# Subtractions of split q and k moved to TensorE, masks to GpSimd, and new orders of work, in a one-block vision kernel

**Profiler page.** One profiled execution on the slowest core, in us unless ns is written; L12 is line 12 of the kernel. 1 busy time (PEld: TensorE's weight loads), 2 busy tenths in 40 slices (PEclk: granted clock), 3 DMA queues, 4 the chain that ended last, 5 costly groups with the idle time before them and its releaser, 6 DMA issues.

```text
span 619.1 us, 12761 instructions
## 1 busy us (share of the span) xinstructions
PE 501.6 (81%) x4600; PEld 417.4 (67%) x4600; DVE 487.7 (79%) x1661; ACT 301.9 (49%) x628; POOL 198.4 (32%) x294
## 2 busy tenths in 40 slices
PE   0055869999999999999999999999999999794910
PEld 0043637978796869787878787878787878582800
DVE  7658288979998899889987998799878787644197
ACT  1231426465656555555555655555565555352233
POOL 7572550074107410733074207330610101000034
PEclk9995769999999999999999999999999999897775
DMA  6331414042404330333133212421131211111025
GB/s 266 116 110 26 121 52 104 2 114 76 121 2 108 82 95 28 95 96 92 31 85 106 75 48 67 107 73 33 52 87 51 55 55 50 70 24 47 0 97 174
DMA packets 46476, 47.85 MB, mean 77 GB/s; under 512 B 5328, under 2 KB 42832, under 8 KB 46160
## 3 DMA queue, kind: packets, MB, share of 16 engines
q1 hardware_dynamic: 39504, 40.77, 23.5%
q10 hardware_dynamic: 6912, 6.29, 3.6%
HBM read 11.13 MB, written 6.29 MB: 28 GB/s over the span
## 4 chain that ended last, share of the span: by engine, by line
PE 59%; DVE 27%; issue 7%; ACT 4%; DMA 1%; ACTq 1%; DVEq 1%; POOL 0%; POOLq 0%
PE stage L975 37%; DVE row_max L888 7%; PE s L1072 5%; PE s L1100 5%; PE pv L1119 4%; PE s L1097 4%; PE stage L969 3%; PE s L1069 2%; DVE xt_lo L870 2%; DVE s L896 2%; DVE row_inv L913 1%; DVE xo L928 1%; DVE tok_t L415 1%; DVE tok_x L415 1%; ACT xn L499 1%
## 5 line engine op out<-in xcount | busy, mean ns | idle before, releaser
L753 ACT ACTIVATE probs<-s 128x512 f32<-128x512 f32 x192 | 108.9, 600 | 63.4 <-PE s L1100 61.3
L975 PE MATMUL stage<-xt_hi,w_hi 128*128 128x256 f32 x320 | 98.2, 307 | 9.1 <-DVE xt_lo L870 6.3
L484 POOL TENSOR_TENSOR ln<-mv,eps 128x2 f32<-128x2 f32 x32 | 11.2, 352 | 282.6 <-DVE mv L478 282.6
L975 PE MATMUL stage<-xt_hi,w_lo 128*128 128x256 f32 x320 | 93.1, 291 | 0.0
L975 PE MATMUL stage<-xt_lo,w_hi 128*128 128x256 f32 x320 | 92.9, 290 | 0.0
L888 DVE TENSOR_REDUCE row_max<-s 128x2 f32<-128x512 f32 x128 | 83.1, 685 | 11.0 <-PE s L1072 10.0
L1072 PE MATMUL s<-k_stack,q_stack 96*128 96x256 bf16 (+1 forms) x512 | 74.4, 256 | 11.3 <-DMA k_stack<-k_parts 6.3
L724 ACT ACTIVATE gate<-stage,gate_b 128x256 f32<-128x256 f32 x96 | 40.3, 472 | 80.1 <-PE stage L975 80.1
L896 DVE CUSTOM_DVE_ANT_0 s<-s,mask_qk 128x128 f32<-128x128 f32 x256 | 65.5, 326 | 13.5 <-issue 13.4
L975 PEld LDWEIGHTS stage<-xt_hi,w_hi 128*128 128x128 f32 x320 | 63.8, 199 | 13.3 <-issue 10.2
L1100 PE MATMUL s<-q_stack,k_stack 98*128 98x256 bf16 (+1 forms) x512 | 72.6, 247 | 0.0
(11 more groups left out here) (128 smaller groups left out, 1203.1 us busy)
## 6 DMA issues: line engine op xcount, KB each, us to landing
q_stack<-q_parts SPq DMA_DIRECT2D x96, 128.0 KB, 2.9
k_stack<-k_parts SPq DMA_DIRECT2D x48, 128.0 KB, 2.6
k_stack<-k_parts ACTq DMA_DIRECT2D x48, 128.0 KB, 3.2
tok_x<-x_in SPq DMA_DIRECT2D x8, 512.0 KB, 3.3
hidden<-tok_x SPq DMA_DIRECT2D x64, 64.0 KB, 2.1
out<-xo SPq DMA_DIRECT2D x16, 256.0 KB, 2.1
spill<-hidden SPq DMA_DIRECT2D x8, 256.0 KB, 3.1
q_stack<-spill SPq DMA_DIRECT2D x2, 1024.0 KB, 5.6
```

Source lines behind the costliest of these rows:

```text
L753: act.activation(probs[:, n % PROB_RING, :], s2[:, n % 2, :], ACT.Exp, scale=SCALE)\
L975: last = pe.matmul(dst, lhs, rhs, start=(n == 0), stop=(n == len(terms) - 1))
```

**Old kernel.**

- median of 3: 619.32 us (618.68 to 621.39)
- the profiled execution: 621.09 us, span of its trace 619.1 us
- TensorE busy / weight load: 501.6 us (81%) / 417.4 us
- VectorE busy: 487.7 us (79%)
- ScalarE busy: 301.9 us (49%)
- GpSimd busy: 198.4 us (32%)
- chain that ended last: PE 59%, DVE 27%, issue 7%, ACT 4%

**Computes.**

```python
h = wavelet(x)              # 3 Haar levels, bands weighted by a sigmoid and softmaxes of learned dots
z = layernorm(h)            # 256 tokens of 256 features, 16 images
q, k, v = z @ Wq.T, z @ Wk.T, z @ Wv.T          # 16 heads of 16
h = h + softmax(causal(q @ k.T / 4)) @ v @ Wo.T
z = layernorm(h)
for t in range(16):         # c: state, 256 tokens x 256
    f, i = sigmoid(z[t] @ wf.T + c @ uf.T + bf), sigmoid(z[t] @ wi.T + c @ ui.T + bi)
    g = tanh(z[t] @ wc.T + c @ uc.T + bc)
    c = f * c + i * g
out = h + tanh(z @ wo.T + c @ uo.T + bo)
```

**Modification.**

- The rests of q and k (the value less its first part, then less its second) are made in the PSUM bank itself by a bfloat16 matmul of a negative identity with the part; ScalarE makes all three parts. Before, VectorE subtracted.
- The causal mask of the transposed scores is no longer added by a matmul ahead of them; GpSimd puts zeros into the exponentials, and PV waits for that.
- The row sums of both halves of the heads go into one tile, with one reciprocal an image.
- The two transposed inputs (of the front and of the back) have a pair of buffers each.
- Each engine has lists of its own for the first four slots and for the last, and the loop's list between.
- At the start the wavelet goes ahead of the state's set-up on VectorE, and of the weight splits on GpSimd; some splits move into the first slots; the first images are moved on two queues.
- At the end images 8 to 15 get their residual from VectorE; the residual of images 0 to 7 is stored to the output early and GpSimd's DMA adds the tanh to it. The loops are unrolled.

```diff
+def minus_part(slot, job, n):
+    parts, ready, done = ...
+    wait(pe, ready[n - 1], slot, lambda t: t + 1)
+    pe.matmul(bank(job), minus_ident_b[:, :], parts[:, n - 1].rearrange("p m t -> p (m t)"), start=False,
+              stop=True, skip_group_check=True).then_inc(done[n - 1], 1)
...
 # ScalarE
-act.copy(q_parts[:, 1], q_rest[:, :].rearrange("p (m t) -> p m t", m=2)).then_inc(q2_ready, 1)
+act.copy(q_parts[:, 1], bank("Q").rearrange("p (m t) -> p m t", m=2)).then_inc(q2_ready, 1)
+act.copy(q_parts[:, 2], bank("Q").rearrange("p (m t) -> p m t", m=2)).then_inc(stage_emptied[JOB_BANK["Q"]], 1)
...
 # VectorE
-dve.tensor_tensor(q_rest[:, :], bank("Q"), q_parts[:, 0]..., ALU.subtract).then_inc(stage_emptied[JOB_BANK["Q"]], 1)
-dve.tensor_tensor(q_parts[:, 2]..., q_rest[:, :], q_parts[:, 1]..., ALU.subtract).then_inc(q3_ready, 1)
...
 # exp_scores, TensorE
-pe.matmul(by_head[:, :, 0:P], ident_b[:, :], mask_kq[:, :].unsqueeze(1).to_broadcast([P, len(heads), P]),
-          start=True, stop=False, skip_group_check=True)
...
 # GpSimd
+elif name == "MASK" and slot.middle:
+    heads, queries = (2, S) if n % 3 < 2 else (4, P)
+    own_keys = probs[:, n % PROB_RING, :].rearrange("p (h q) -> p h q", q=queries)[:, :, 0:P]
+    wait(pool, probs_ready, slot, lambda t: S2_BANKS * (t - 1) + n + 1)
+    pool.affine_select(out=own_keys, in_=own_keys, compare_op=ALU.is_ge, fill=0.0, base=0,
+                       pattern=[[0, heads], [1, P]], channel_multiplier=-1).then_inc(probs_masked, 1)
...
 # times_v, TensorE
-wait(pe, probs_ready, slot, lambda t: S2_BANKS * (t - 1) + 3 * (g + 1))
+wait(pe, probs_masked, slot, lambda t: S2_BANKS * (t - 1) + 3 * (g + 1))
...
 # VectorE, once an image
+elif name == "NORM" and slot.middle:
+    dve.reciprocal(row_sum[:, :], row_sum[:, :]).then_inc(inv_ready, 1)
...
 # buffers
-xt = [sb("xt_hi", [P, KT, S], F32R), sb("xt_lo", [P, KT, S], F32R)]
+xt1, xt2 = ([sb(f"xt{which}_hi", [P, KT, S], F32R), sb(f"xt{which}_lo", [P, KT, S], F32R)] for which in (1, 2))
...
 # the list of TensorE in the repeating part
-PE_ORDER = """K' S2_0' S2_1' WO' S2_2' S2_3' V' S2_4' S2_5' PV_0' S2_6' S2_7' PV_1' XT2' S2_8' S1_0' S2_9' SUM' S1_1' F'
-    S1_2' S1_3' I' S2_10' S1_4' S1_5' S2_11' G' S1_6' S1_7' X' S1_8' PV_2' S1_9' XT1 S1_10' S1_11' PV_3' MT
-    Q""".split()
+PE_ORDER = """S1_4' I' S1_5' S2_10' S1_6' S2_11' X' S1_7' S1_8' PV_2' S1_9' XT1 S1_10' S1_11' PV_3' Q K QR_1 MT KR_1 G'
+    S2_0 QR_2 S2_1 KR_2 WO S2_2 S2_3 V S2_4 S2_5 PV_0 S1_0 SUM S2_6 S2_7 S1_1 XT2 PV_1 S1_2 S2_8 S2_9 S1_3 F""".split()
...
 # the end, GpSimd
+pool.wait_ge(spilled, 16 * RING)
+for k in range(RING):
+    pool.wait_ge(tanh_ready, k + 1)
+    pool.dma_start(rows_of(k), xo[:, k * IMG:(k + 1) * IMG].rearrange("p (i c) -> p i c", i=TILES),
+                   accum_op=ALU.add).then_inc(accumulated, 16)
```

More of the change, by code:

```diff
@@ L101, with program, steps @@
 SLOTS = IMAGES + 2
+FIRST_BODIES, LAST_BODY = 4, 15
+ORDERS = {"PE": (PE_FIRST, PE_ORDER, PE_LAST), "ACT": (ACT_FIRST, ACT_ORDER, ACT_LAST),
+          "DVE": (DVE_FIRST, DVE_ORDER, DVE_LAST), "POOL": (POOL_FIRST, POOL_ORDER, POOL_LAST),
+          "SP": (SP_FIRST, SP_ORDER, SP_LAST)}
+def program(engine):
+    first, every, last = ORDERS[engine]
+    bodies = range(FIRST_BODIES if first else 0, LAST_BODY if last else SLOTS + 1)
+    steps = [tuple(step.split(".")) for step in first]
+    steps += [(step.rstrip(LATE), t - step.endswith(LATE)) for t in bodies for step in every]
+    return [(step, int(t)) for step, t in steps + [tuple(step.split(".")) for step in last]]
+def steps(engine):
+    for step, t in program(engine):
+        name, _, n = step.partition("_")
+        yield name, int(n or 0), Slot(t)
 def runs(t, job):
@@ L115, in job_number @@
     n = 1 if bank == JOB_BANK["SUM"] else 0
[L116 to L122, removed]
+    for job, t in program("PE"):
+        if job in JOB_BANK and JOB_BANK[job] == bank:
+            if (t, job) == (of_slot, of_job):
+                return n
+            n += runs(t, job)
     return n
@@ L127, in jobs_before, with __init__ @@
     return job_number(JOB_BANK[job], t, job)
-def body_and_place(step):
-    place = [name.rstrip(LATE) for name in SP_ORDER].index(step)
-    return int(SP_ORDER[place].endswith(LATE)), place
 def spills_before(t):
-    (spill_late, spill_at), (pair_late, pair_at) = body_and_place("SPILL"), body_and_place("PAIR")
-    return t + pair_late - spill_late - (spill_at > pair_at) - 1
+    order = program("SP")
+    return sum(step == "SPILL" and 0 <= of - 2 < RING for step, of in order[:order.index(("PAIR", t))])
 class Slot:
[L145 to L153, removed]
+    def __init__(self, t):
+        self.t, self.par = t, t % 2
+        self.front = 0 <= t < IMAGES
+        self.middle = 1 <= t <= IMAGES
+        self.back = 2 <= t < SLOTS
+        self.pair = t >= 0 and t // 2 + 1 < PAIRS
+        self.next_front = 0 <= t < IMAGES - 1
     def has(self, job):
@@ L160, in has, with build @@
         return self.front if job in FRONT else self.back
[L162 to L167, removed]
     def at(self, count):
-        if self.k is None:
-            return count(self.t)
-        return self.k * (count(self.t + 2) - count(self.t)) + count(self.t)
+        return count(self.t)
 def wait(eng, sem, slot, count):
[L178 to L189, removed]
+    if count(slot.t) > 0:
+        eng.wait_ge(sem, count(slot.t))
+def build(nc, x, weights, tok_w, tok_b, col_b, bo, halves, out):
     ctx = ExitStack()
@@ L526, in stack_part, with rows_of @@
                                   parts[:, part].rearrange("p m t -> p (m t)")).then_inc(done, 16)
+        def rows_of(image):
+            return out[bass.ds(image, 1)].rearrange("o (i p) c -> p (o i) c", p=P)
         @block.sync
@@ L540, in _ @@
             sp.wait_ge(tok_step, TOK_STEPS)
-            move_hidden(sp, 0)
+            for i in range(2):
+                move_hidden(sp, 0, [i], [0])
             for i in range(2):
@@ L544, in _ @@
             sp.dma_start(tok_x[:, :], x[1]).then_inc(tok_in, 16)
[L546 to L550, removed]
+            for name, n, slot in steps("SP"):
+                if name == "PIX" and slot.pair and slot.par == 0 and slot.t > 0:
                     for i in range(2):
                         wait(sp, hidden_in[i], slot, lambda t: HIDDEN_DMAS * (t // 2 + 1))
[L553 to L578, removed]
@@ L597, in _ @@
-            sp.wait_ge(stored, 16 * IMAGES)
+                    sp.dma_start(tok_x[:, :], x[slot.t // 2 + 1]).then_inc(tok_in, 16)
+                if name == "MT" and slot.middle:
+                    wait(sp, mt_emptied, slot, lambda t: t)
+                    sp.dma_start(q_stack[QK_ROWS:S2_ROWS, 1 - slot.par].rearrange("r h t -> r (h t)"),
+                                 max_rows[:, :]).then_inc(max_stacked, 16)
+                if name == "P" and slot.front:
+                    part = n
+                    if part < 2:
+                        wait(sp, (q1_ready, q2_ready)[part], slot, lambda t: t + 1)
+                    else:
+                        emptied(sp, slot, "Q")
+                    stack_part(sp, slot, q_stacked, q_parts, q_stack, Q_BLOCKS, part)
+                    if part == 0:
+                        wait(sp, k1_ready, slot, lambda t: t + 1)
+                        stack_part(sp, slot, k_stacked, k_parts, k_stack, K_BLOCKS, part)
@@ new lines, in _ @@
+                if name == "SPILL" and slot.back and slot.t - 2 < RING:
+                    emptied(sp, slot, "WO")
+                    sp.dma_start(rows_of(slot.at(lambda t: t - 2)),
+                                 residual(slot, 2).rearrange("p (i c) -> p i c", i=TILES)).then_inc(spilled, 16)
+                if name == "PAIR" and slot.pair and slot.par == 1:
+                    if slot.t + 1 >= RING:
+                        wait(sp, spilled, slot, lambda t: 16 * spills_before(t))
+                    tok_wait(sp, slot, TOK_STEPS)
+                    move_hidden(sp, slot.at(lambda t: t + 1))
@@ L600, in _ @@
+            for k in range(RING, IMAGES):
+                sp.wait_ge(summed, k - RING + 1)
+                sp.dma_start(rows_of(k), xo[:, k * IMG:(k + 1) * IMG].rearrange("p (i c) -> p i c", i=TILES))\
+                  .then_inc(stored, 16)
+            sp.wait_ge(stored, 16 * (IMAGES - RING))
+            sp.wait_ge(accumulated, 16 * RING)
         @block.gpsimd
@@ L628, in _ @@
             pool.wait_ge(ffn_in, 16)
-            tok_wait(pool, FIRST_PAIR, TOK_STEPS)
-            split_weights(WF, UF)
             ln_rstd(pool, BEFORE_FIRST, 0)
-            split_weights(UF, len(SPLIT))
-            def slot_pool(now):
-                for name, n, slot in now.steps(POOL_ORDER):
-                    if name == "FWD" and slot.pair and slot.par == 0:
-                        if n == 0:
-                            wait(pool, tok_in, slot, lambda t: 16 * (t // 2 + 2))
-                        tok_forward(pool, slot, [n])
```

(180 more changed lines are left out.)

429 lines of the change are left out of this document (183 added, 246 removed).

**After the run.** Faster: a run takes 6.9% less time than it did.

The changed kernel takes 577.24 us (median of 4, 575.98 to 577.82), the one before 619.0 us in the same comparison: a ratio of 0.9306, 95% interval 0.9284 to 0.9329. The span of the profiled execution falls from 619.1 to 575.6 us, by 43.5.

What follows compares the result with a forecast made beforehand. TensorE was taken to set the pace, VectorE following closely. From 619 us, 39 in the repeating part, 8 at the start and 7 at the end came off: 565 us, likely between 545 and 597; chance of faster 0.87.

Steps and rivals of the forecast that it cites:

- TensorE's work, 0.9 us less an image: Repeating part: twelve mask matmuls out (about 1.7 us an image), four 512-column subtractions in (0.85 us), net 0.9 us less.
- TensorE's stalls, 1.7 us less an image: Repeating part: with VectorE below the pace and a second transposed-input buffer, TensorE loses 1.7 us of waiting an image.
- The steady term: Repeating part: 2.6 us less an image, 0.9 of TensorE work and 1.7 of waiting, over 15 images 39 us.
- VectorE, 3.9 us less an image: Repeating part: VectorE loses four subtractions (about 0.67 us each) and one 1.75 us reciprocal, gains an addition of about 0.5.
- The masks on GpSimd: Repeating part: twelve masks add an estimated 9.6 us an image to GpSimd's 11.6; 21 of 33 us fits.
- the rival with exposed masks: Masks behind GpSimd's wavelet cost 3.6 us an image, PSUM subtractions perhaps 2 more: near 636 us; chance of slower 0.09.
- The start, 8 us: First 62 us, holding 18 us of TensorE work: an earlier first normalisation and order give perhaps 8 us.
- The end, 7 us: Last 39 us: 24 VectorE additions at 0.66 us, without GpSimd beside them and without loops, give some 7 us.

Runs made afterwards that it cites:

- the moved wait: Changed kernel with the last two pieces of VectorE's wavelet dots put behind the second normalisation's shift and the state's low part in the loop's list: 594.23 us.

**Why the prediction was right, and what was wrong inside it.**

**The main cause.** The change saves 42 us (619.0 to 577.24), and mostly not in the repeating part. Cut at the same pieces of work, the span falls by 43.5 us: 14.4 up to the first output projection, 8.75 over the ten images in the middle, 16.6 in the last slots, 4.0 behind the final state's term; the two slots between the first stretch and the middle lose 0.4. The main cause is that TensorE waits less while the pipeline fills and empties: it is idle 41.9 us instead of 53.8 up to the first output projection and 9.0 instead of 17.5 in the last slots. Its granted clock there is higher as well, 0.90 instead of 0.83 and 0.98 instead of 0.91, so its matmuls take less time. The lists of their own for the first and last slots are the largest single part: with the loop's lists in the first four slots the kernel took 587.81 us, with the loop's lists to the end 589.98, so 10.6 and 12.7 us. With each, most of the idle time came back at the end concerned (49.9 us at the start, 17.9 in the last slots), and the period in the middle stayed at 30.5 us. The sum, 23.3 us, is an estimate, since the two were not taken out together. That the time came inside the range is in good part luck: a steady gain sized three times too large stood against two ends of which the larger part was not counted.

**TensorE's work, 0.9 us less an image: right.** Twelve mask matmuls out, four subtractions in: the busy time fell from 29.91 to 29.03 us, by 0.88.

**TensorE's stalls, 1.7 us less an image: this step failed.** The prediction had two images in 66 us, 62.98 of them busy, and took 1.7 us of waiting off each. Even by that row only 1.5 us an image were idle. Two images took 62.8; 66 was the length of a window drawn through the trace, not the distance between two like instructions. TensorE's recorded idle time was 1.46 us an image, less than the fall that was forecast, and it fell only to 1.35. The steady term, 39 us, measured 8.75 over ten images; at the same 0.87 us each fifteen would give 13.

**Why the stalls stayed.** The old waits, for the negated maxima (2.4 us in four images) and the transposed input's low part (1.3), are gone from the list. In their place TensorE waits for the second normalisation (2.1, where it had been 0.3), the stacking of q (1.5) and the rests of k through PSUM (0.9). With the mask matmul put back on TensorE, GpSimd's masks kept, the period rose by only 0.46 us for about 1.7 us of matmuls, and the idle time fell to 0.52 an image: these matmuls run largely in time in which TensorE would wait anyway, so taking them out gave less than their length.

**VectorE, 3.9 us less an image: mis-sized, and part given back to GpSimd.** Its busy time fell from 27.85 to 25.28, by 2.57. About 1.05 of the rest is two small steps that now meet GpSimd's wavelet: the negated maxima went from 220 to 729 ns in the mean, and the addition of sums takes 962 in the mean, where it took 420 with GpSimd out of its way. In all 16 images of the changed kernel the first of them took 180 to 183 ns nine times and 512 to 1280 ns seven times. One meeting, VectorE and then GpSimd in the changed kernel's timelines (start, length):

```profile
293.65 1.28 DVE L857 TENSOR_SCALAR neg_max_parts<-row_max 128x32 bf16<-128x32 f32 x1
294.96 0.19 DVE L860 SCALAR_TENSOR_TENSOR neg_max_parts<-row_max,neg_max_parts 128x32 bf16<-128x32 f32 x1
295.07 1.51 DVE L928 TENSOR_TENSOR second_sum<-second_sum 128x256 f32<-128x256 f32 x1
```

```profile
292.35 2.54 POOL L437 TENSOR_TENSOR tok_t<-tok_c 128x512 f32<-128x512 f32 x2
294.97 2.76 POOL L442 TENSOR_TENSOR tok_x<-tok_t 128x512 f32<-128x512 f32 x2
```

The first step of VectorE ends at 294.93, when GpSimd's pair ends (294.89); the third at 296.58, some 0.2 us behind the middle of the next pair (296.35). Each waits until a GpSimd instruction ends. The Trainium skill's page "SBUF — State Buffer", section "Terms", describes the port pair that the two share as an exclusive lock held for a full instruction, the loser blocked; these rows agree. VectorE's time is not free even so: 3.8 us an image put back onto it, as two reductions of constants, made 604.76 us and a period of 32.4 us, longer than before the change; one of them, 1.9 us, made 587.78 us and 31.2. But these prices hold the clock too: with both, TensorE was idle 0.9 us an image more than in the changed kernel and needed 1.0 us more for its matmuls, at a granted clock of 0.96 instead of 0.99.

**The masks on GpSimd: no loss, as the sum had it.** 9.6 us an image were estimated and 6.4 measured; TensorE's list of waits shows none for them, so the rival with exposed masks did not come about. The q and k subtractions through PSUM, put at up to 2 us an image in that rival, show 0.9 us of waiting in four images. Its time of 636 us is also not the sum of its terms: 3.6 and 2 us an image over 15 images on top of 565 us make 649.

**The start, 8 us: right in kind, too small.** Up to the first transposed input 4.9 us are saved. Before, VectorE set up the state there, which took 1.75 us, and two 12-element steps of the softmax took 0.84 and 1.19 us while GpSimd split weights; after, they take 0.17 each and GpSimd waits. The first slots give 9.6 us more.

**The end, 7 us: the additions came out, the stores and the last slots were left out.** 16 additions fell from 1016 to 684 ns each with no GpSimd addition beside them, and VectorE's last addition ends 15.3 us behind the start of the final state's term instead of 23.8, so the additions gave 8.6 us. But the stores behind them then took 8.6 us instead of 4.1, and the whole tail fell only from 27.9 to 23.9: 4.0 of the 7 us. What the prediction left out altogether is the time from slot 14 to the state's term: 113.0 to 96.4 us.

**What stays open.** Of the last slots' 16.6 us, 10.7 went back with the loop's lists there. The other 6 are busy time of TensorE, 89.2 us where it had been 95.6: fewer matmuls and a higher granted clock, not taken apart. The second transposed-input buffer, the single reciprocal, the new order in the loop itself and the work moved at the start were not tried each by itself, so of the 0.87 us an image in the middle it is not shown which part gave what.

**What to carry to other kernels.**

Measure a period from one instruction to the same instruction later, never from a window's length: the idle time of the pacing engine is the most that any relief of its waits can give. In a pipeline of few repetitions, cut the span at like pieces of work and price fill and drain by themselves; the order that suits the steady state, used at the two ends as well, cost some 23 of 577 us here (an estimate from two runs). Before a longer stretch is put down to a wait alone, compare TensorE's busy time for the same matmuls and its granted clock: about half of what extra VectorE work cost in the middle here was longer busy time of TensorE for no more matmuls. An engine's list, run in order, keeps a gain only if the last wait moves with it: a step postponed on one engine stalls another where its result stands early in the other's list.

**What the runs showed of the hardware.**

- TensorE, 2.9 us idle for the dots' sum, found its granted clock at 0.70 and then 0.50 in the next two stretches of 2 us, the lower of its two levels, 1.2 of 2.4 GHz; 16 products with v took 1.39 us in the chain instead of 0.79. With the four groups behind them it is 6.29 instead of 4.70 us, so the moved wait cost about 1.6 us of slow matmuls beside its length.
- With 3.8 us an image more on VectorE, TensorE's granted clock was 0.96 in the mean of ten images, where it was 0.99 without and 1.00 in the kernel before; TensorE was busy 302.6 us instead of 292.1 with no more matmuls recorded.
- A mask over 256 columns took GpSimd 0.40 us where it ran by itself and over 512 columns 0.64, less than in proportion to 0.295 for 128.
- GpSimd's two normalisation steps on 128x2 elements took 0.82 and 1.31 us beside VectorE's dots, and 0.20 and 0.71 without.
